# One transformer block on eight cores: the product of probabilities and v in fp32, v stationary

### What is the reference?

```python
nx = _ada_rmsnorm(x, time_emb, w_norm1, t1_w1, t1_b1, t1_w2, t1_b2)
q, k, v = (nx @ w + b for w, b in qkv)          # [s, 16 heads, 32], q and k with rotary positions
scores = jnp.einsum('bshd,bthd->bhst', q, k) / jnp.sqrt(jnp.float32(HEAD_DIM))
probs = jax.nn.softmax(scores, axis=-1)
attn = jnp.einsum('bhst,bthd->bshd', probs, v).reshape(b, s, D_MODEL)
x = x + attn @ wo + bo
nx = _ada_rmsnorm(x, time_emb, w_norm2, t2_w1, t2_b1, t2_w2, t2_b2)
x = x + (gelu(nx @ w_gate) * (nx @ w_up)) @ w_down
```

### What was edited?

The exponential is taken once, tile by tile, into fp32. The product with v has v (fp32, 32 columns) beside 32 columns of ones as the stationary operand and a 128x512 tile of fp32 probabilities as the moving one. Two heads share a PSUM bank: the even head's result goes to partitions 0 to 63, the odd head's to 64 to 127, their matmuls in turn. The result has features on partitions, so the transposes on TensorE are gone. VectorE transposes the denominators in 32x32 blocks, inverts one column of each block, and transposes them back; GpSimd multiplies, for four heads at a time (VectorE for the last four). The score buffers are six single banks, four for the last four blocks; the probabilities have eight slots of one tile. A block of the loop is half the keys of two heads. The diff, cut to its core:

```diff
+def block_probs(b):
+
+    return [(2 * (b // 2) + c, 2 * (b % 2) + k) for k in range(2) for c in range(2)]
+
...
-        v = sb("v", [P, TT, H, VW], F16)
-        p32 = sb("p32", [P, 2, 2 * S])
-        probs = sb("probs", [P, 2, 2, TT * S], F16)
+        v = sb("v", [P, TT, HP, 3 * HD])
+        probs = sb("probs", [P, SLOTS, S])
...
-            def second_low(h, j):
-
-                if h >= 2 and j == 0:
-                    k, uses = RING[("pv", h - 2)]
-                    pool.wait_ge(ring_filled[k], uses + 1)
-                n, before = PAIR[("probs", h, j)]
-                pool.wait_ge(*exp_done(h, j))
-                if high_by_vector(h, j):
-                    pool.wait_ge(p_hi, 2 * (h - LATE) + j + 1)
-                else:
-                    pool.wait_ge(pair_free[n], before + 1)
-                keys = slice((2 * j + 1) * S, 2 * (j + 1) * S)
-                nc.gpsimd.tensor_tensor(probs[:, h % 2, 1, keys], p32[:, j, S:2 * S], probs[:, h % 2, 0, keys], ALU.subtract).then_inc(p_lo_second, 1)
...
+            def divide(g):
+
+                pool.wait_ge(den_set, g + 1)
+                pool.wait_ge(o_copied, HT * (g + 1))
+                nc.gpsimd.tensor_tensor(osb[:, g, :], osb[:, g, :], den_inv, ALU.mult).then_inc(o_set, 1)
...
-            def scores(kind, h, j):
-
-                n, before = PAIR[(kind, h, j)]
+            def scores(kind, h, t):
+
+                n, before = BANK[(kind, h, t)]
                 if before:
-                    pe.wait_ge(pair_free[n], before)
-                for i in range(2):
-                    t = 2 * j + i
-                    if kind == "max":
-                        mm = nc.tensor.matmul(pairs[n][:, i, :], qS[0:96, h, t * P:(t + 1) * P], kS[0:96, h, :], start=True, stop=True)
-                    else:
-                        mm = nc.tensor.matmul(pairs[n][:, i, :], kS[:, h, t * P:(t + 1) * P], qS[:, h, :], start=True, stop=True)
-                mm.then_inc(pair_filled[n], 1)
+                    pe.wait_ge(bank_free[n], before)
+                if kind == "max":
+                    mm = nc.tensor.matmul(bank[n], qS[0:96, h, t * P:(t + 1) * P], kS[0:96, h, :], start=True, stop=True)
+                else:
+                    mm = nc.tensor.matmul(bank[n], kS[:, h, t * P:(t + 1) * P], qS[:, h, :], start=True, stop=True)
+                mm.then_inc(bank_filled[n], 1)
...
-            def probs_v(h):
-                ps, filled = ring_turn("pv", h)
-                pe.wait_ge(p_lo_first, 2 * h + 2)
-                pe.wait_ge(p_lo_second, 2 * h + 2)
-                for s in range(TT):
-                    for k in range(TT):
-                        for a in range(2):
-                            mm = nc.tensor.matmul(ps[:, s * VW:(s + 1) * VW], probs[:, h % 2, a, k * S + s * P:k * S + (s + 1) * P],
-                                                  v[:, k, h, :], start=(k == 0 and a == 0), stop=(k == TT - 1 and a == 1))
-                mm.then_inc(filled, 1)
-
-            def transpose_output(k):
-                ps, filled = ring_turn("ot", k)
-                pe.wait_ge(o_set, HT * (k + 1))
-                for t in range(TT):
-                    mm = nc.tensor.transpose(ps[:, t * P:(t + 1) * P], osb[:, t, k * P:(k + 1) * P], ident32[:, :])
-                mm.then_inc(filled, 1)
+            def probs_v(b):
+                i = b // 2
+                if b == 0:
+                    pe.wait_ge(ring_free[0], RING_USES[0])
+                    pe.wait_ge(v_hi, TT)
+                    pe.wait_ge(memory_set, 2)
+                elif b % 2 == 0:
+                    pe.wait_ge(o_copied, 2 * i)
+                    pe.wait_ge(den_turn, 2 * i)
+                for h, k in block_probs(b):
+                    pe.wait_ge(*bank_read("probs", h, k))
+                for h, k in block_probs(b):
+                    at = 2 * HD * (h % 2)
+                    mm = nc.tensor.matmul(ring[0][at:at + 2 * HD, :], v[:, k, i, HD * (h % 2):HD * (h % 2 + 2)], probs[:, slot(h, k), :], start=(k == 0), stop=(k == TT - 1))
+                mm.then_inc(pv_done, 1)
...
-            for h in range(H):
-                if h % HT == 0:
-                    pe.wait_ge(mrow_in[h // HT], 16)
-                scores("probs", h, 0)
-                if h + LEAD < H:
-                    score_maxima(h + LEAD, 0)
-                scores("probs", h, 1)
-                for m, k in WO_STEP.get(h, []):
+            for b in range(H):
+                if b % HT == 0:
+                    pe.wait_ge(mrow_in[b // HT], 16)
+                for t, (h, k) in enumerate(block_probs(b)):
+                    scores("probs", h, k)
+                    if b + LEAD < H:
+                        scores("max", b + LEAD, t)
+                for m, k in WO_STEP.get(b, []):
                     project_output(m, k)
-                if h:
-                    probs_v(h - 1)
-                if h + LEAD < H:
-                    score_maxima(h + LEAD, 1)
-                for _, n in within_step(h):
+                if b:
+                    probs_v(b - 1)
+                for _, n in within_step(b):
                     t2_layer(n)
-                for use in after_step(h):
-                    if use[0] == "mt":
-                        transpose_maxima(use[1])
-                    else:
-                        transpose_output(use[1])
+                for use in after_step(b):
+                    transpose_maxima(use[1])
...
-                nc.scalar.activation(v[:, t, :, 0:HD], ring[k][:, :].rearrange("p (h d) -> p h d", h=H), ACT.Copy, scale=UNSCALE).then_inc(v_hi, 1)
+                nc.scalar.activation(v[:, t, :, :].rearrange("p i (c d) -> p i c d", c=3)[:, :, 0:3:2, :], ring[k][:, :].rearrange("p (i c d) -> p i c d", i=HP, c=2),
+                                     ACT.Copy, scale=UNSCALE).then_inc(ring_free[k], 1)
+                act.wait_ge(ring_free[k], before + 1)
+                act.sem_inc(v_hi, 1)
...
-            def exponentials(h, j):
-
-                n, before = PAIR[("probs", h, j)]
-                act.wait_ge(pair_filled[n], before + 1)
-                if h:
-                    act.wait_ge(p_lo_first, 2 * (h - 1) + j + 1)
-                    act.wait_ge(p_lo_second, 2 * (h - 1) + j + 1)
-                nc.scalar.activation(p32[:, j, :].rearrange("p (k s) -> p k s", k=2), pairs[n][:, :, :], ACT.Exp, scale=1.0 / SQRT_HD).then_inc(exp_done(h, j)[0], 1)
-                tiles = 2 - high_by_vector(h, j)
-                if tiles == 0:
-                    return
-                if h >= 2 and j == 0:
-                    k, uses = RING[("pv", h - 2)]
-                    act.wait_ge(ring_filled[k], uses + 1)
-                nc.scalar.activation(probs[:, h % 2, 0, 2 * j * S:(2 * j + tiles) * S].rearrange("p (k s) -> p k s", k=tiles), pairs[n][:, 0:tiles, :],
-                                     ACT.Exp, scale=1.0 / SQRT_HD).then_inc(pair_free[n], 1)
-
-            def copy_pv(h):
-                k, before = RING[("pv", h)]
-                act.wait_ge(ring_filled[k], before + 1)
-                if h >= 2:
-                    act.wait_ge(*ring_read("pv", h - 2))
-                nc.scalar.copy(pvl[:, h % 2, :, :], ring[k][:, 0:TT * VW].rearrange("p (t c) -> p t c", t=TT)[:, :, HD:2 * HD]).then_inc(pv_copied, 1)
-
-            def output_high(i):
-                k, before = RING[("ot", i)]
-                act.wait_ge(ring_filled[k], before + 1)
-                nc.scalar.activation(nx[:, 0, i, :], ring[k][:, :], ACT.Identity, bias=vec("bv")[:, i:i + 1]).then_inc(ot_hi, 1)
+            def exponentials(h, k):
+
+                n, before = BANK[("probs", h, k)]
+                act.wait_ge(bank_filled[n], before + 1)
+                nc.scalar.activation(probs[:, slot(h, k), :], bank[n], ACT.Exp, scale=1.0 / SQRT_HD).then_inc(bank_free[n], 1)
+
+            def copy_pv(i):
+                act.wait_ge(pv_done, 2 * i + 2)
+                for c in range(2):
+                    h = 2 * i + c
+                    at = HD * (h % HT)
+                    nc.scalar.copy(osb[at:at + HD, h // HT, :], ring[0][3 * HD * c:3 * HD * c + HD, :]).then_inc(o_copied, 1)
+
+            def output_high(g):
+                act.wait_ge(o_set, g + 1)
+                nc.scalar.activation(nx[:, 0, g, :], osb[:, g, :], ACT.Identity, bias=vec("bv")[:, g:g + 1]).then_inc(ot_hi, 1)
...
+            def head_max(h, t):
+                n, before = BANK[("max", h, t)]
+                dve.wait_ge(bank_filled[n], before + 1)
+                nc.vector.tensor_reduce(mx[:, h, t:t + 1], bank[n], AX_X, ALU.max).then_inc(bank_free[n], 1)
...
-            def probs_low(h, j):
-
-                n, before = PAIR[("probs", h, j)]
-                if j == 0 and h >= 2:
-                    k, uses = RING[("pv", h - 2)]
-                    dve.wait_ge(ring_filled[k], uses + 1)
-                dve.wait_ge(*exp_done(h, j))
-                tile = 2 * j * S
```

(249 more changed lines are left out.)

33 lines of the change are left out of this document (8 added, 25 removed).

### What did one profiled run look like?

How to read it: one execution, slowest core, us unless ns; L and a number is a source line. 1 busy time by engine, 2 the same in 40 slices (tenths; PEclk the granted TensorE clock), 3 DMA queues, 4 the chain that set the end, 5 groups by cost and what they waited for, 6 DMA issues and landing times.

```text
span 325.4 us, 4662 instructions; the slowest of 8 cores (318.1 to 325.4 us)
## 1 busy us (share of the span) xinstructions
PE 280.4 (86%) x1796; PEld 153.8 (47%) x1796; DVE 203.0 (62%) x296; ACT 152.0 (47%) x213; POOL 63.0 (19%) x71
## 2 busy tenths in 40 slices
PE   0399879998988988666968939999999999999995
PEld 0399734473546564333544633444444444444442
DVE  1286879997899599979995556536253425252113
ACT  1527486443247799976674514444242424331110
POOL 1001100000006486687885020000000000000000
PEclk9999999985997699978798756999999999999999
DMA  6999892477500600009201442250500000000003
GB/s 171 360 332 335 287 339 65 133 189 202 123 16 2 209 2 19 3 16 299 91 2 44 163 181 88 107 194 2 193 0 2 0 0 2 0 0 2 1 0 129
DMA packets 9173, 35.02 MB, mean 108 GB/s; under 512 B 1056, under 2 KB 4768, under 8 KB 7072
## 3 DMA queue, kind: packets, MB, share of 16 engines
q1 hardware_dynamic: 9152, 34.74, 33.0%
HBM read 31.06 MB, written 3.15 MB: 105 GB/s over the span
## 4 chain that ended last, share of the span: by engine, by line
PE 51%; DVE 10%; issue 7%; POOL 4%; ACT 4%; DMA 3%; POOLq 1%; SPq 0%; ACTq 0%; DVEq 0%
PE ring L429 16%; PE pair L429 14%; PE pair L640 12%; POOL probs L386 3%; PE pair L521 3%; ACT p L774 3%; DVE probs L1081 3%; PE ring L545 3%; DVE mx L1026 3%; DVE probs L1077 2%; DMA qk_split<-qhl 2%; PE pair L563 2%; DMA attn_area<-qk_split 1%; ACT probs L781 1%; DVE x2T L1160 1%
## 5 line engine op out<-in xcount | busy, mean ns | idle before, releaser
L386 POOL TENSOR_TENSOR probs<-p,probs 128x512 f16<-128x512 f32 x32 | 44.9, 1405 | 22.1 <-ACT probs L781 15.8
L429 PE MATMUL pair<-nx,attn_area 128*128 128x512 f16 x192 | 45.2, 394 | 2.4 <-DVE nx L980 2.4
L640 PE MATMUL pair<-hT,attn_area 128*128 128x512 f16 x192 | 43.7, 379 | 0.0
L1026 DVE TENSOR_REDUCE mx<-pair 128x2 f32<-128x1024 f32 x32 | 38.4, 1215 | 8.4 <-PE pair L521 8.4
L429 PE MATMUL ring<-nx,attn_area 128*128 128x512 f16 x192 | 42.7, 379 | 0.0
L774 ACT ACTIVATE p<-pair 128x1024 f32<-128x1024 f32 x32 | 33.1, 1034 | 8.0 <-POOL probs L386 4.9
L429 PEld LDWEIGHTS pair<-nx,attn_area 128*128 128x128 f16 x192 | 19.3, 101 | 27.0 <-issue 3.2
L545 PE MATMUL ring<-v,probs 128*128 128x65 f16 x512 | 20.7, 203 | 11.7 <-POOL probs L386 7.9
L429 PEld LDWEIGHTS ring<-nx,attn_area 128*128 128x128 f16 x192 | 18.8, 98 | 22.7
L640 PEld LDWEIGHTS pair<-hT,attn_area 128*128 128x128 f16 x192 | 18.8, 98 | 22.6
L545 PEld LDWEIGHTS ring<-v,probs 128*128 128x128 f16 x512 | 19.2, 104 | 19.3 <-DVE osb L1091 15.6
(11 more groups left out here) (128 smaller groups left out, 374.0 us busy)
## 6 DMA issues: line engine op xcount, KB each, us to landing
mods_w<-in_gud SPq DMA_DIRECT2D x4, 1536.0 KB, 7.8
mods_w<-in_t SPq DMA_DIRECT2D x1, 3072.0 KB, 15.0
attn_area<-qk_split SPq DMA_DIRECT2D x12, 256.0 KB, 4.5
stage<-in_gud SPq DMA_DIRECT2D x2, 1536.0 KB, 6.5
probs<-in_gud SPq DMA_DIRECT2D x2, 1536.0 KB, 7.3
probs<-in_w_proj SPq DMA_DIRECT2D x4, 512.0 KB, 8.7
mods_w<-in_t SPq DMA_DIRECT2D x1, 2048.0 KB, 19.1
attn_area<-in_wqkvo SPq DMA_DIRECT2D x2, 1024.0 KB, 22.8
```

What stands on the lines that cost most here:

```text
L386: nc.gpsimd.tensor_tensor(probs[:, h % 2, 1, keys], p32[:, j, S:2 * S], probs[:, h % 2, 0, keys], ALU.subtract).then_inc(p_lo_second, 1)
L429: mm = nc.tensor.matmul(ps, lhs(p, k), rhs(q, k), start=(k == 0 and p + q == 0), stop=(k == KT - 1 and (p, q) == PARTS[-1]))
L640: mm = nc.tensor.matmul(bank[m], wdn[:, f // GF % 4, p, f % GF, m * P:(m + 1) * P], hT[:, q, f % 3, :], start=(f == 0 and p + q == 0), sto ...
L1026: nc.vector.tensor_reduce(mx[:, h, 2 * j:2 * j + 2], pairs[n][:, :, :], AX_X, ALU.max).then_inc(pair_free[n], 1)
```

### What were the times without the change?

| | |
|---|---|
| time, median of 2 runs | 332.48 us (330.13 to 334.83) |
| profiled execution, its own time | 327.32 us |
| its span, slowest core | 325.4 us |
| TensorE busy | 280.4 us (86%) |
| VectorE busy | 203.0 us (62%) |
| ScalarE busy | 152.0 us (47%) |
| GpSimd busy | 63.0 us (19%) |
| chain of waits, share by TensorE, "issue", VectorE, ScalarE, GpSimd | 51%, 7%, 10%, 4%, 4% |

### What was predicted before the run?

The prediction took the chain of waits between ScalarE, VectorE and GpSimd, not TensorE, to bound attention. Saving 6.5 us there and perhaps 3 us by the clock gave 332.5 - 9.5 = 323 us, between 312 and 346.

### What happened to the run time?

Change in run time: -3.9%.

| | before | after |
|---|---|---|
| time, median of 10 and 11 runs | 331.53 us | 315.52 us |
| ratio to before | | 0.961 (0.957 to 0.965) |
| profiled execution, its own time | 327.32 us | 316.26 us |
| its span, slowest core | 325.4 us | 314.5 us |
| spans of the eight cores | 318.1 to 325.4 us | 311.7 to 314.5 us |

The medians contain a few disturbed runs and the ratio leaves them out, so the ratio is the result: 3.9% faster, about 13 us.

A forecast was written before the change was run, and what follows sets the result against it.

The forecast's parts named there:

- The clock term: Attention loop: a busier TensorE should also keep its granted clock, saving perhaps 3 us more.
- The column halves overlap: Product with v: two heads' column halves run at the same time, 1.5 us a head in place of 3.0.
- The forecast of 348 us without overlap: Strongest opposite case: product 3.0 us a head, blocks 5.6 and 4.3 us, TensorE bound; slower by over 2% had 0.22.
- the first nine blocks: Loop start: eight scores 2.6 us plus product 1.5 make 4.1 us a block; with small layers, 42 us in all.
- the last seven blocks: Loop end, four scores a block: bound by ScalarE, 7 x 3.1 = 22 us.
- the forecast's 70.5: Old loop, first low half at 97.65 us to product with v at 168.11 us: 70.5 us, 4.4 a head.
- the 6.5 us forecast for the work: Attention loop: 64 us after the change against 70.5 before, 6.5 us saved, apart from the clock.
- the end of the stretch: After the loop: copy, transpose, inverse, product and split stay about as long.

### Why the prediction came out as it did

The forecast was 323 us, 9.5 us less; measured is a ratio of 0.961, about 13 us less. The direction and the main mechanism held. Two terms were mis-sized, one bound was named wrongly, one row was misread, and two of the agreements are luck.

- **Main cause: splitting the probabilities into high and low halves bounded attention.** The forecast said that ScalarE, VectorE and GpSimd, passing the probabilities on to one another, and not TensorE, bound the loop. Shown: the kernel before with the splitting alone left out, and all its TensorE work kept, took 302.94 us against 329.48, and its stretch from the first to the last product with v 49.1 us. That stretch takes 68.2 us in the kernel before on a core that keeps its clock, and 62.4 us after the change on the slowest core: of the 19.1 us that the splitting cost, the change keeps 5.8 and gives 13.3 back to its fp32 product, the new bound. With fp16 in that product the stretch is 49.6 us and the changed kernel takes 306.99 us against 315.52.
- **Not told by the forecast: how much of the bound is VectorE's own load.** From 112 to 140 us, with the granted clock at 1.00, VectorE was busy 27.2 of 28 us before. From 140 to 168 us it was busy 24.7 of 28 us, and the exponential, the rounding and the subtraction, on three engines, follow one another in 4.39 us a head. So the passing on shows near the end of the loop and a full VectorE in the middle; no run parts what each cost.
- **The clock term was mis-sized: 3 us forecast, about 6.4 us measured.** The forecast took it for a side effect of a busier TensorE and had no row for its size. The kernel before with some score matmuls simply issued twice, no other change, took 322.73 us against 329.48, a ratio of 0.981. In the profile of the kernel before, the slowest core had a mean granted clock of 0.63 over the first 14 us of the loop, that is much of it at 1.2 GHz; with the matmuls doubled it is 1.00 through the loop on every core, as it is after the change. So roughly half of the gain is the clock of the slowest of eight cores, and the other half the work: 0.981 - 0.961 = 0.020 of 329.5 us is 6.6. The Trainium skill, "TensorE: Matmul & The Clock Gate", section "What's actually happening", says that the throttled clock is the default and activity releases it. The run with doubled matmuls agrees, from 0.63 to 1.00 in the worst stretch.
- **The column halves overlap, as assumed, but the product was priced too low.** Forecast 1.5 us a head with overlap and 3.0 without; measured 1.94 and, with both heads moved to one half, 3.65 us. The price was scaled up from fp32 transposes of 128 columns, 0.19 us each, to 0.75 us a matmul; in one half a matmul took 3.65/4 = 0.91 us. The forecast of 348 us without overlap has its counterpart in the 342.40 us of the kernel with both heads in one half. The Trainium skill, "TensorEngine Tiling (Array Packing)", section "Theoretical Speedup", gives up to 2x for a dimension of at most 64. Here it is 3.65/1.94 = 1.88.
- **Right by luck: the first nine blocks.** Forecast were 4.7 us each with the small layers, measured 4.5 (102.24 to 138.52 us, eight steps). But in the block from 110.45 to 115.06 us the eight scores took 1.8 us where 2.6 were forecast, the product 1.9 for 1.5, and the small layer 0.9 for about 0.6: the errors cancel.
- **Wrong: the last seven blocks would be bound by ScalarE at 3.1 us each.** From 140 to 168 us TensorE is busy 26.6 of 28 us and ScalarE 22.9; the last blocks start their products 3.5 us apart (138.52 to 163.24 us, seven steps). TensorE carries the output projection there as well, which the forecast's step left out.
- **Misread: the end of the old loop.** The forecast took the product at 168.11 us for the last, but the chain of waits has one more, at 174.16 us. From the first low half at 97.65 us to the start of the last product, at 174.00, are 76.4 us in place of the forecast's 70.5. Of these, 5.6 us are what core 6 lost by its clock (73.8 against 68.2 us from first to last product), and without them 70.8 are left, by chance nearly the 70.5 of the sum. So that the 6.5 us forecast for the work meet the 6.6 measured is luck too.
- **Nearly right: the end of the stretch stays as long.** From the start of the last product to the gate and up matmuls it took 21.2 us before on core 6 (174.00 to 195.23) and 20.3 after (163.24 to 183.54). On core 3, whose granted clock was higher there before (0.82 against 0.71 on core 6), it took 18.8 us (169.89 to 188.65) and 20.7 after (161.97 to 182.63).

### What carries over to other kernels?

Where several engines work on each tile in turn, look at the busy share of each by stage: over the whole span VectorE was busy 62%, but in the middle of the loop 27.2 of 28 us. Then price the work by leaving it out with all the other work kept: here the splitting was worth about 26 us with the clock that came back (ratio 0.921), and the new product took about 13 us of that again. When the metric is the slowest of several cores, look at the granted clock of every core by stage; a stretch in which TensorE waits much can cost through its clock as well, and cheap repeated matmuls show how much (here 2%). Two fp32 matmuls with 64 columns of weights each are worth pairing in two column halves (1.94 against 3.65 us for four), and a change that rests on it should be priced without the overlap too.

### What was not expected of the hardware?

- Issuing some score matmuls twice made the kernel 2% faster (322.73 against 329.48 us), by the granted clock alone as far as the trace shows. In the kernel before, core 6 was granted 0.50 from 102 to 110 us and core 4 was granted 1.00; why, with about the same matmuls just before, stays open.
- VectorE's transpose of a 32x512 fp32 tile took 712 ns, as long as one of 128x512 (711 ns); a ScalarE copy of 32x512 took 576 ns against 602 for an exponential of 128x512. In these rows a quarter of the partitions saved next to nothing.
- The fp32 matmul of 512 columns appears as two records of 592 ns (median). The eight records of a block take 3.65 us in one column half and 1.94 us in two.
